# Cross-attention and expert layer: order of last routing, tables, second group's norms and first loads

**Trace summary.** The page is one execution under the profiler, slowest core; times in us unless marked ns, Lnnn a source line. Parts: engine busy times, 40 slices in busy tenths (PEclk is TensorE's granted clock), DMA queues, the critical chain, the costliest instruction groups (busy, mean ns, idle before and its releaser), DMA issues.

```text
span 386.2 us, 10564 instructions
## 1 busy us (share of the span) xinstructions
PE 356.7 (92%) x3621; PEld 250.5 (65%) x3621; DVE 269.6 (70%) x746; ACT 177.2 (46%) x432; POOL 147.2 (38%) x211
## 2 busy tenths in 40 slices
PE   6797999999999999999999899968999999999991
PEld 2333445544545455454445489958899999999990
DVE  5775777887888878877768776656765656656650
ACT  6525545565554655545455553242243433433420
POOL 5324131145435453442413314646243433434432
PEclk9999999999999999999999999989999999999996
DMA  7353330424214221120101211213332111111100
GB/s 240 120 147 106 100 96 29 130 85 146 91 57 150 87 76 67 44 71 30 59 5 42 71 36 57 82 40 95 99 102 64 56 49 57 48 42 60 44 12 1
DMA packets 27860, 28.91 MB, mean 75 GB/s; under 512 B 6033, under 2 KB 21654, under 8 KB 27808
## 3 DMA queue, kind: packets, MB, share of 16 engines
q1 hardware_dynamic: 24880, 21.58, 18.4%
q0 software_dynamic: 2784, 6.32, 4.7%
q10 hardware_dynamic: 144, 0.33, 0.4%
HBM read 16.26 MB, written 7.95 MB: 63 GB/s over the span
## 4 chain that ended last, share of the span: by engine, by line
PE 72%; DVE 15%; issue 3%; ACT 3%; POOL 2%; DMA 1%; DVEq 1%; POOLq 0%
PE ps_s L691 16%; PE ps_s L861 16%; PE ps_t L874 15%; DVE nmax L1011 8%; PE ps_o L739 6%; PE ps_a L660 4%; PE ps_s L697 3%; PE ps_t L710 2%; PE ps_tt L758 2%; PE ps_a L667 2%; DMA xin<-in_x 1%; PE ps_m L750 1%; PE ps_m L772 1%; DVE rt L951 1%; DVE kbuf L1210 1%
## 5 line engine op out<-in xcount | busy, mean ns | idle before, releaser
L557 ACT ACTIVATE ex<-ps_t 128x1024 f32<-128x1024 f32 x64 | 65.5, 1024 | 84.4 <-PE ps_t L722 84.4
L1011 DVE TENSOR_REDUCE nmax<-ps_s 128x8 f32<-128x1024 f32 x62 | 75.8, 1222 | 27.6 <-PE ps_s L697 26.9
L861 PE MATMUL ps_s<-xn,kbuf 128*128 128x128 f32 x624 | 78.9, 280 | 2.0 <-DVE kbuf L1199 1.7
L861 PEld LDWEIGHTS ps_s<-xn,kbuf 128*128 128x128 f32 x624 | 74.4, 195 | 3.5 <-DVE kbuf L1199 2.7
L691 PE MATMUL ps_s<-kbuf,natq 32*128 32x512 f32 x248 | 69.9, 639 | 6.7 <-DVE nmax L1011 5.9
L874 PE MATMUL ps_t<-w,kbuf 128*128 x624 | 76.0, 275 | 0.0
L874 PEld LDWEIGHTS ps_t<-w,kbuf 128*128 128x128 f32 x624 | 73.0, 192 | 0.0
L710 PE MATMUL ps_t<-qblk,natk 32*128 32x512 f32 x256 | 72.1, 639 | 0.6 <-ACT ex L557 0.6
L615 ACT ACTIVATE kbuf<-ps_s,kbuf 128x128 f32<-128x128 f32 x156 | 44.6, 368 | 28.9 <-PE ps_s L861 28.9
L504 POOL DMA_INDIRECT out<-qblk x39 | 45.9, 1177 | 20.6 <-issue 20.6
L1210 DVE TENSOR_SCALAR kbuf<-ps_s,kbuf 128x128 f32<-128x128 f32 x156 | 43.8, 343 | 5.8 <-PE ps_s L861 4.2
(11 more groups left out here) (143 smaller groups left out, 466.9 us busy)
## 6 DMA issues: line engine op xcount, KB each, us to landing
qblk<-rows SPq DMA_DIRECT2D x39, 128.5 KB, 2.1
w<-in_L_ffn_W SPq DMA_DIRECT2D x8, 512.0 KB
xin<-in_x SPq DMA_DIRECT2D x8, 256.0 KB, 4.1
cT<-in_ctxT SPq DMA_DIRECT2D x8, 256.0 KB, 3.0
kbuf<-natk SPq DMA_DIRECT2D x32, 64.0 KB, 3.2
qblk<-natq SPq DMA_DIRECT2D x32, 64.0 KB, 2.2
rows<-cols SPq DMA_DIRECT2D x9, 128.5 KB, 2.6
nmr<-nmt SPq DMA_DIRECT2D x64, 4.0 KB
```

Of the source, the lines that this page charges most:

```text
L557: nc.scalar.activation(ex[:, r % EXB], ps_t[:].rearrange("p b (h l) -> p (b h) l", h=HQ), ACT.Exp, scale=SCALE).then_inc(exp_done, 1)
L861: i = mm(ps_s[:, e, c * P:(c + 1) * P], w1s[j % 2][:, e, c * P:(c + 1) * P], xtT[j % 2], start=True, stop=True)
L1011: nc.vector.tensor_reduce(nmax[m % 2][:, half * 2 * HQ:(half + 1) * 2 * HQ], bank[:].rearrange("p b (h l) -> p (b h) l", h=HQ), AX.X, ALU. ...
```

**Timings so far.**

| | before |
|---|---|
| median of 3 runs | 387.95 us (387.71 to 390.38) |
| profiled execution | 388.05 us, span 386.2 us |
| mean granted TensorE clock | 0.987 |
| PE (TensorE matmul) busy | 356.7 us, 92% |
| DVE (VectorE) busy | 269.6 us, 70% |
| ACT (ScalarE) busy | 177.2 us, 46% |
| POOL (GpSimd) busy | 147.2 us, 38% |
| chain of waits | PE 72%, DVE 15%, issue 3%, ACT 3%, POOL 2% |

**Computes.**

```python
q = rotary(layernorm(x) @ Wq.T + bq); k = rotary(ctx @ Wk.T + bk); v = ctx @ Wv.T + bv
x = x + softmax(q k^T * 8**-0.5 - causal * 1e7) v @ Wo.T + bo      # per head
n = layernorm(x)
h = mod(int(n[:, 0] + n[:, 1]), 8)                                   # experts h and h+1, weight 1/2 each
x = x + 0.5 * sum over e in (h, h+1): relu(n @ W1[e] + b1[e]) @ W2[e] + b2[e]
```

**Change tried.**

- Load queue: the first weights (`w_first`) are issued by SyncE, behind the first x and the first context, where ScalarE issued them.
- Second group: its variance (VectorE), its power (`rstd`, GpSimd) and its norms (`norm_x`, ScalarE) are taken out of the rounds and stand right behind the first group's; on ScalarE they stand ahead of two clears of `vaug`.
- Scatters: the last group's power (`rstd2`) stands ahead of the scatters of its round, and the scatters of groups 5, 6 and 7 are placed anew.
- Last group's routing: its four norms are split over two rounds, its ranks come one tile later, its places are read one round later.
- VectorE: in woven tiles the statistics, classes and one-hots (`rest_of_round`) and the parts of the second table stand behind the relu, ahead of `finish`; the second table is spread over tiles 9 to 12.

```diff
 # SyncE
             load_ctx(0)
+            sp.dma_start(w_first[:], a["w_first"]).then_inc(w_in, 16)
             sp.dma_start(w_rest[:], a["w_rest"]).then_inc(w_rest_in, 16)
 # GpSimd
             rstd(0)
+            rstd(1)
             add_bo(0)
...
-                if h == 1 and group(g + 2, 1):
+                if h == 1 and group(g + 2, 2):
                     rstd(g + 2)
...
+                if h == (7 if g < NG else 6) and group(g - 1):
+                    rstd2(g - 1)
                 if g - 2 == NG - 1:
-                    if h in (0, 1):
-                        scatter(g - 2, 2 * h)
-                        scatter(g - 2, 2 * h + 1)
+                    if h in (1, 2):
+                        scatter(g - 2, 2 * h - 2)
+                        scatter(g - 2, 2 * h - 1)
+                elif g - 2 == NG - 2:
+                    if h in (3, 4, 5, 7):
+                        scatter(g - 2, min(h - 3, 3))
+                elif g - 2 == NG - 3:
+                    if h in (3, 4):
+                        scatter(g - 2, 2 * h - 6)
+                        scatter(g - 2, 2 * h - 5)
                 elif group(g - 2):
                     if h in (3, 5):
                         scatter(g - 2, h // 2 - 1)
                     if h == 6:
                         scatter(g - 2, 2)
                         scatter(g - 2, 3)
-                if h == (7 if g < NG else 6) and group(g - 1):
-                    rstd2(g - 1)
 # ScalarE
-            act.dma_start(w_first[:], a["w_first"]).then_inc(w_in, 16)
...
             norm_x(0)
             evac_xT(0)
+            norm_x(1)
             for i in (1, 2):
                 clear(vaug[i][:].rearrange("p b h w -> p (b h w)"))
...
-                if h == 3 and group(g + 2, 1):
+                if h == 3 and group(g + 2, 2):
                     norm_x(g + 2)
...
-                if h == 6 and g == NG:
-                    norm_route(g - 1, range(GB))
+                if h in (6, 7) and g == NG:
+                    norm_route(g - 1, (2 * h - 12, 2 * h - 11))
 # TensorE
-                if h == 7 and g == NG:
-                    ranks(g - 1)
+                if h == 0 and g == NG + 1:
+                    ranks(g - 2)
 # VectorE
             stats_x(1, range(GB))
+            variance_x(1)
             ones_in(0)
...
-                if h == (3 if g - 2 < NG - 1 else 0) and group(g - 2):
+                if h == (3 if g - 2 < NG - 1 else 1) and group(g - 2):
                     route_place(g - 2)
...
                     maxima(p)
-                if h == 0 and group(g + 2, 1):
+
+            def rest_of_round(r, n, t, g, h):
+
+                if h == 0 and group(g + 2, 2):
                     variance_x(g + 2)
                 if h == 1 and group(g - 2) and g - 2 < NG - 1:
                     route_class(g - 2)
...
-            def rest_blocks():
+            def places_known():
 
                 dve.wait_ge(place_read, NG)
                 nc.vector.tensor_copy(padi[:], place[(NG - 1) % 2][:]).then_inc(pad_ready, 1)
-                blocks_of(NG - 1, ALU.is_gt)
+
+            def rest_blocks():
+
                 prefix()
...
                     round_of(*of_round(FIRST_SLOT + j))
                 if j == 9:
-                    rest_blocks()
-                if j == 10:
-                    rest_classes()
-                if j == 11:
-                    rest_rows()
+                    places_known()
                 if j + 1 < NT:
                     stage_w1(j + 1)
                 relu(j)
+                if FIRST_SLOT + j < TO:
+                    rest_of_round(*of_round(FIRST_SLOT + j))
+                if j == 9:
+                    blocks_of(NG - 1, ALU.is_gt)
+                if j == 10:
+                    rest_blocks()
+                if j == 11:
+                    rest_classes()
+                if j == 12:
+                    rest_rows()
                 finish(j - 1)
```

More of the change, by code:

```diff
@@ L1222, in _ @@
                 round_of(*at)
+                rest_of_round(*at)
                 if at[0] == FIRST_SLOT - 5:
@@ L1234, in _ @@
             round_of(*of_round(FIRST_SLOT))
+            rest_of_round(*of_round(FIRST_SLOT))
             for j in range(1, NT):
```

**Outcome.** New time over old: 1.014, so slower.

| | before | after |
|---|---|---|
| median | 389.16 us (4 runs, 387.71 to 390.44) | 394.74 us (4 runs, 392.30 to 396.43) |
| ratio | | 1.014, 95% interval 1.011 to 1.017 |
| profiled execution | 388.05 us, span 386.2 us | 395.06 us, span 393.3 us |
| mean granted TensorE clock | 0.987 | 0.958 |
| PE busy | 356.7 us | 365.7 us |

A forecast was written before the change was run, and what follows sets the result against it. In the woven tiles it took TensorE, about 3.7 us a tile, as the bound while VectorE, about 3 us a tile, stays ahead. Sum: 387.95 - 4.5 (tiles) - 0.5 (start) = 383.0 us, range 380.6 to 386.0.

The forecast's parts named there:

- The start: Start of the kernel: earlier second-group norms and a sooner first x, less the later clearing, counted as a 0.5 us gain.
- the late clears: Start, ScalarE: the 3.70 us of clearing slips behind the second group's norms, to about 18.7 us, before VectorE's first maxima.
- that uses up most of the gain: Start: the clearing VectorE needs before its first maxima was said to use up most of the gain, leaving 0.5 us.
- the lower clock in its own sum: Woven tiles: after the 3.3 us routing gap, 16 matmuls take 3.60 us instead of 1.79; gap and clock together 5.1 us.
- its sentence for the other side: Late clearing holds VectorE 2 us at the start; a gap and low clock in the weave; about 389.5 us, no separate chance.
- The first x and the first weights: Start: the first x, for which VectorE idles 2.19 us, no longer shares DMA engines with the first weights; within the 0.5 us.
- The woven tiles: First expert tiles woven with the end of attention: about 7 us winnable, less 2.5 us of waits, a 4.5 us gain.
- The 3.3 us wait for routing: Woven tiles: the last group's routing holds the ranks' matmuls for 3.3 us; expected gone.
- the block at the lower clock: Woven tiles: the block of 16 matmuls behind the routing gap takes 3.60 us in place of 1.79; low clock expected gone.
- 1.7 us of waits for staged weights: Woven tiles, behind the gap: the tables cost 1.7 us of waits for staged weights, counted in the 7 us winnable.
- where the prediction left 2.5: Woven tiles: 2.5 us of waits left, with routing and tables on VectorE between TensorE's tiles and norms ahead of a relu.
- The sum: Whole kernel: 387.95 less 4.5 for the tiles and 0.5 for the start, giving 383.0 us.

**Why the prediction was wrong.**

The cause of the slowdown is the place of the second group's norms on ScalarE, ahead of two clears of `vaug`. They wait 2.91 us for GpSimd's power (the step that turns the variance into a factor) and push the start of the clears from 11.71 to 15.21 us. VectorE needs both clears before it goes on, so TensorE stands idle for 3.3 us from about 17 us, and then runs at the lower clock until about 46 us. With the norms behind the clears, and nothing else changed, the kernel took 383.95 us instead of 394.74. With VectorE as late as before, but the wait filled with matmuls on zeros, it took 386.27 us, with the clock at full speed. So of the 10.8 us about 8.5 are the clock and about 2.3 the lateness. The new load queue isn't needed for it: with the first weights issued by ScalarE again and all else as changed, the wait was again 3.3 us, and three of four executions took 392.41 to 395.52 us (the fourth 383.67, without a trace).

**The start, foretold as a gain of 0.5 us: this step failed.** The prediction saw the order and the time right: it put the end of the late clears at about 18.7 us (measured 18.90), ahead of VectorE's first maxima. It then only set VectorE's delay against what the earlier norms and the sooner x would gain, "that uses up most of the gain", and did not ask what TensorE had to do meanwhile. It had nothing: its next matmul overwrites a bank that VectorE must first rotate from, and that rotation too stands behind the clears. So the term put at a gain of 0.5 us was a loss of 10.9 (394.74 us against 383.83 with the start as it was and only the rest of the change made). The prediction had the lower clock in its own sum, 1.8 us behind a 3.3 us gap in the tiles, and in its sentence for the other side it set the clock's fall in the tiles and only 2 us of delay at the start. The gap of the same length at the start cost more than four times as much in clock, 8.5 us.

**The first x and the first weights.** The statistics did start 1.67 us sooner, but the projection of the keys then waited for the weights until 6.82 us (6.56 before). With the start left as it was and only the rest of the change made, the time was 383.83 us, and with the new start and the clears in place 383.95: the gain of 0.5 us did not show.

**The woven tiles, foretold as a gain of 4.5 us: right, and somewhat low.** The traces of the two kernels give 5.8 us for the tiles, and the kernel with that part of the change alone took 5.2 us less than the kernel before. The 3.3 us wait for routing, the block at the lower clock (3.60 us, now 2.02) and 1.7 us of waits for staged weights went, as foretold. In their place came 0.4 us for a relu and 1.2 us for a tile's rows. That is 1.6 us where the prediction left 2.5. The second was not foretold: GpSimd issues the last group's scatters in pairs between stores, as before, but now one tile later. One store's data were ready at 275.03 us, as a scatter of 1.31 us was about to start, and the store was issued at 276.78; the tile loads and the pads queue behind it on SyncE. That the scatters caused that delay is read from the trace; no run took them away.

**The sum.** 389.2 less 5.2 for the tiles, plus 10.8 for the start, is 394.8 us; measured 394.74. That it closes shows little, since the 10.8 is itself the measured time less that of the kernel with the norms behind the clears; it says that this kernel and the one with the old start agree.

The Trainium skill, "TensorE: Matmul & The Clock Gate", section "Part 1: The HAM clock gate", says that TensorE falls to 1.2 GHz after idling and returns to 2.4 GHz after sustained work. The first half agrees with this case, where the clock fell in the wait of 3.3 us. The second agrees in the tiles of the kernel before, where the clock was back about 3.5 us after it fell, but not at the start of the kernel after, and there the measurement stands: from 20 to 44 us TensorE was busy for 22.6 of 24 us and stayed at 1.2 GHz.

**What to carry to other kernels.**

Before work is moved forward on an in-order engine, look at what stands behind it in that engine's program. Here four short norms that nobody needed until later held up two clears that VectorE needed at once.

When an engine is made late, ask which matmul of TensorE waits at that moment and for how long, and price the gap by the clock behind it, not by its length alone: about 2.3 us for the lateness and 8.5 us for the clock here. Where a wait of TensorE can't be avoided, matmuls on zeros in it are a cheap test of whether the clock is what costs, and here won 8.5 us.

A change of several parts that comes out slower may hold a gain: the parts in the tiles alone were worth 1.5%.

**What the runs showed of the hardware that was not expected.**

The same length of wait had very different prices. In the tiles of the kernel before TensorE waited 3.3 us, and had its clock back in about 3.5 us (granted clock in single windows of 1 us of TensorE):

```profile
257.00:258.00 1.00, 1.00 (x6) 0.50 0.37 114
258.00:259.00 1.00, 1.00 (x7) 0.50 0.00 0
259.00:260.00 1.00, 1.00 (x7) 0.50 0.00 0
260.00:261.00 1.00, 1.00 (x9) 0.80 0.21 74
261.00:262.00 1.00, 1.00 (x11) 1.00 0.00 0
```

At the start of the kernel after it stayed at 1.2 GHz for about 27 us, though TensorE had hardly a wait until 41 us. The two differ in the work: behind the gap in the tiles come matmuls with 128 rows of weights, and at the start mostly ones with 32 (the scores), with shorter stretches of 128 rows between them. Whether that is the reason wasn't tried. In the kernel before the same scores ran at 1.00 over this stretch.

A wait of 3.3 us isn't needed for the fall either. In the trace of the kernel with the old start and the new tiles TensorE had waits of 1.6 and 0.8 us at 9.3 to 12.3 us, and the clock fell there. Four matmuls of 128x512 with 128 rows of weights followed, and it came back:

```profile
11.00:12.00 1.00, 0.53 (x4) 0.93 0.53 188
13.00:14.00 1.00, 1.00 (x2) 0.50 0.17 66
15.00:16.00 1.00, 1.00 (x6) 0.87 0.00 0
```

The kernel before had waits of 1.1 and 0.8 us in that place, and its clock stayed at 1.00.

The fall behind the long wait is also not certain. With the queue put back one execution of four kept a mean clock of 0.990, and with the norms behind the clears one of four had 0.969 and took 388.39 us, where the others took 381.66 to 384.01; it has no trace, so where its clock was low isn't known.
